# Group norm on VectorE, four buffers for s, h on GpSimd, and two tiles of the down projection side by side

**Trace summary.** How to read it: one execution, slowest core, us unless ns; L and a number is a source line. 1 busy time by engine, 2 the same in 40 slices (tenths; PEclk the granted TensorE clock), 3 DMA queues, 4 the chain that set the end, 5 groups by cost and what they waited for, 6 DMA issues and landing times.

```text
span 1035.3 us, 10777 instructions; the slowest of 8 cores (1021.5 to 1035.3 us)
## 1 busy us (share of the span) xinstructions
PE 746.1 (72%) x3266; PEld 331.0 (32%) x3266; DVE 844.1 (82%) x668; ACT 659.7 (64%) x560; POOL 202.3 (20%) x183
## 2 busy tenths in 40 slices
PE   0000064988888790079999998888888997999996
PEld 0000021433333340023565443333333333444443
DVE  4899899989899999999769999999999999342222
ACT  6774796778787775976547777776667766211110
POOL 3211001011111000001103333433333434221010
PEclk9999986777778885568889999999999999999999
DMA  9862455333333009989786655555655557799771
GB/s 217 181 173 82 112 135 124 45 32 31 31 31 29 3 1 231 280 242 290 219 178 159 158 153 155 160 162 158 167 163 144 145 138 195 215 319 311 244 253 62
DMA packets 210010, 158.63 MB, mean 153 GB/s; under 512 B 178960, under 2 KB 178960, under 8 KB 209952
## 3 DMA queue, kind: packets, MB, share of 16 engines
q1 hardware_dynamic: 172688, 109.87, 41.8%
q0 software_dynamic: 37264, 48.07, 18.5%
HBM read 92.37 MB, written 36.70 MB: 125 GB/s over the span
## 4 chain that ended last, share of the span: by engine, by line
DVE 40%; PE 32%; issue 16%; ACT 6%; DMA 3%; SPq 2%; DVEq 1%; ACTq 0%; POOL 0%; POOLq 0%
PE P L1078 14%; PE P L493 12%; DVE QO L1006 10%; DVE AM L984 9%; PE P L885 5%; DVE RA L996 4%; DVE am L404 2%; DVE SA L990 2%; DVE mC L427 2%; DVE xt L411 1%; SPq L812 1%; ACT xt L301 1%; DVE At L620 1%; ACT RG L541 1%; DVE mix_k L431 1%
## 5 line engine op out<-in xcount | busy, mean ns | idle before, releaser
L902 PE MATMUL P<-wT,xqT 128*128 128x512 bf16 (+1 forms) x1536 | 312.1, 363 | 37.2 <-ACT sE L949 27.9
L902 PEld LDWEIGHTS P<-wT,xqT 128*128 128x128 bf16 x1536 | 149.0, 98 | 200.5 <-issue 53.2
L493 PE MATMUL P<-mix_k,wk 128*128 128x512 bf16 x256 | 77.7, 478 | 159.8 <-DVE mix_k L431 130.9
L927 ACT ACTIVATE XB<-XB,big 128x2048 f32<-128x2048 uint16 (+2 forms) x58 | 111.0, 1914 | 97.5 <-DVE XB L998 97.5
L1078 PE MATMUL P<-wdT,hqT 128*128 128x512 bf16 x704 | 154.8, 383 | 5.3 <-DMA wdT<-QO 4.4
L1006 DVE SCALAR_TENSOR_TENSOR QO<-QU,SA 128x2048 bf16<-128x2048 bf16 (+2 forms) x58 | 130.8, 2255 | 7.3 <-ACT QU L932 7.1
L984 DVE TENSOR_REDUCE AM<-XB 128x128 f32<-128x2048 f32 (+2 forms) x58 | 125.8, 2169 | 8.8 <-DMA XB<-wd 8.7
L998 DVE SCALAR_TENSOR_TENSOR XB<-XB,RA 128x2048 f32<-128x2048 f32 (+2 forms) x58 | 126.6, 2182 | 6.1
L853 POOL TENSOR_TENSOR XB<-GS,sE 128x1024 f32<-128x1024 f32 x42 | 99.8, 2376 | 124.6 <-DVE QO L1006 100.7
L932 ACT ACTIVATE QU<-XB,nbig 128x2048 uint16<-128x2048 f32 (+2 forms) x58 | 111.0, 1914 | 8.7 <-DVE QO L1006 0.4
L1097 DVE TENSOR_TENSOR YO<-FS,sL 128x1024 f32<-128x1024 f32 x16 | 19.6, 1225 | 97.8 <-ACT FS L1089 68.4
(11 more groups left out here) (116 smaller groups left out, 924.1 us busy)
## 6 DMA issues: line engine op xcount, KB each, us to landing
XB<-wg SPq DMA_DIRECT2D x22, 512.0 KB, 3.9
XB<-wu SPq DMA_DIRECT2D x22, 512.0 KB, 4.3
hqT_d<-HT POOLq DMA_DIRECT2D x44, 256.0 KB, 2.8
hqT<-hqT_d SPq DMA_DIRECT2D x12, 704.0 KB, 7.1
xt<-x SPq DMA_DIRECT2D x16, 512.0 KB, 6.1
s_d<-sE POOLq DMA_DIRECT2D x16, 512.0 KB, 6.5
XB<-wd SPq DMA_DIRECT2D x16, 512.0 KB, 5.0
xL<-x SPq DMA_DIRECT2D x16, 512.0 KB, 7.4
```

The lines of the kernel that those rows point to most:

```text
L493: last = pe.matmul(ps[:, p_off + 512 * q:p_off + 512 * (q + 1)], wch[w][c % 2][:, 128 * j:128 * (j + 1)], mix[w][:, S * j + t_off + 512 * ...
L902: last = pe.matmul(ps[:, 1024 * g + w * a:1024 * g + w * (a + 1)], xqT[:, D * (ti + a) + 128 * j:D * (ti + a) + 128 * (j + 1)], wT[n % 3][ ...
L927: act.activation(XB[q % 4][:, 0:NW[q]], XB[q % 4][:, :].bitcast(U16)[:, 1:2 * NW[q]:2], AF.Identity, bias=big[:, 0:1], scale=UP).then_inc( ...
```

**Timings so far.**

| what | value |
|---|---|
| time, median of 3 runs | 1034.12 us (1033.08 to 1036.55) |
| the profiled execution's own time | 1036.36 us |
| its span, slowest of 8 cores (core 1) | 1035.3 us (others 1021.5 to 1032.4) |
| busy over the span: TensorE, VectorE, ScalarE, GpSimd | 72%, 82%, 64%, 20% |
| period of a job on VectorE, 421.5 to 503.3 us | 8.18 us (ten jobs) |
| share of the DMA engines, core 1, 405 to 450 us | 1.04 |
| granted TensorE clock, core 1: 450 to 530, 530 to 880, 880 to 1035 us | 0.81, 1.00, 0.97 |

**Reference program.**

```python
# per batch element: xn = layernorm(x), shape 2048 x 1024
xr, xk, xv = mixes of xn with xn shifted by one token
r, k, v = xr @ W_r.T, xk @ W_k.T, xv @ W_v.T
wkv = recurrence over the tokens of (k, v), 16 heads x 64
rwkv = sigmoid(r) * wkv
normed = (rwkv - mean) * rsqrt(var + eps) * gamma + beta   # mean, var: one per head, over all tokens
s = normed @ W_o.T

def fp4_linear(x, w):     # q: blocks of 16 along the last axis,
    return q(x) @ q(w).T  # scaled by absmax/6, rounded to 0 .5 1 1.5 2 3 4 6
gate, up = fp4_linear(xn, w_gate), fp4_linear(xn, w_up)    # 2816 columns each
h = silu(gate) * up
out = x + s * silu(fp4_linear(h, w_down))
```

**Change tried.** The group norm's eight pieces are applied by `tensor_scalar` on VectorE, ahead of the scaling of job 1, where ScalarE's `activation` applied them between its roundings; `project(0)` now waits for one piece at a time. The moved tiles of s use four buffers, `sE` and `GS`, where they used two, and ScalarE moves them two by two from round 2 on, not from round 6 on. GpSimd multiplies silu(gate) with up for all 44 units, where VectorE did so for the first two. ScalarE does the silu of unit u + 3, not u + 2, ahead of the rounding of unit u. In the down projection the first 16 steps of tiles 0 and 1 stand ahead of the wait for the last block of w_down, where those of tile 0 alone did.

```diff
--- before.py
+++ after.py
@@ -367,10 +367,9 @@
         act.activation(grs[:, :], gln[:, :], AF.Exp, scale=-0.5).then_inc(grs_ready, 1)
 
     def normed(c):
-        act.wait_ge(bia_ready, 1)
-        act.wait_ge(rw_squared, NH)
-        act.activation(nrm[:, S * c:S * (c + 1)], nrm[:, S * c:S * (c + 1)], AF.Identity,
-                       bias=bia[:, c:c + 1], scale=scl[:, c:c + 1]).then_inc(nrm_ready, 1)
+        vec.wait_ge(bia_ready, 1)
+        vec.tensor_scalar(nrm[:, S * c:S * (c + 1)], nrm[:, S * c:S * (c + 1)], scl[:, c:c + 1], bia[:, c:c + 1],
+                          OP.mult, OP.add).then_inc(nrm_ready, 1)
 
     def vec_R():
         def moments(p):
@@ -694,6 +693,7 @@
     GS = [sb(f"GS{b}", [128, 1024]) for b in range(2)]
     sE = [sb(f"sE{b}", [128, D]) for b in range(2)]
     US = sE
+    sR = sE + GS
 
 
     LEAD = 20
@@ -732,29 +732,13 @@
     wo_in = sem("wo_in")
     s_done = sem("s_done")
     s_moved = sem("s_moved")
-    s_out = [sem("s_out0"), sem("s_out1")]
+    s_out = [sem(f"s_out{b}") for b in range(4)]
     xqT_in = sem("xqT_in")
     xb_in = [sem(f"xb_in{b}") for b in range(4)]
     gateup_done = sem("gateup_done")
     silu_ready = sem("silu_ready")
     up_ready = sem("up_ready")
-    h_ready = sem("h_ready")
     hp_ready = sem("hp_ready")
-    VH = 2
-
-
-    def h_free(eng, u):
-        if u < VH:
-            eng.wait_ge(h_ready, u + 1)
-        else:
-            eng.wait_ge(hp_ready, u - VH + 1)
-
-    def up_free(eng, u):
-        if u < VH:
-            eng.wait_ge(h_ready, u + 1)
-        else:
-            eng.wait_ge(up_ready, u - VH + 1)
-
     absmax_ready = sem("absmax_ready")
     scale_ready = sem("scale_ready")
     rinv_ready = sem("rinv_ready")
@@ -842,12 +826,12 @@
                        woT_h.ap().rearrange("(c p) d -> p c d", p=128)).then_inc(wo_in, 16)
         for i in range(NT):
             pool.wait_ge(s_moved, i + 1)
-            pool.dma_start(s_d.ap()[128 * i:128 * (i + 1), :], sE[i % 2][:, :]).then_inc(s_out[i % 2], 16)
-
-        for u in range(VH, NU):
+            pool.dma_start(s_d.ap()[128 * i:128 * (i + 1), :], sR[i % 4][:, :]).then_inc(s_out[i % 4], 16)
+
+        for u in range(NU):
             q = q_of_unit[u]
             pool.wait_ge(silu_ready, u + 1)
-            pool.wait_ge(up_ready, u - VH + 1)
+            pool.wait_ge(up_ready, u + 1)
             pool.wait_ge(rounded, q - 3)
             pool.wait_ge(q_ready, q - 2)
             pool.tensor_tensor(XB[q % 4][:, 0:1024], GS[u % 2][:, :], US[u % 2][:, :],
@@ -881,6 +865,8 @@
         if i >= 2:
             pe.wait_ge(s_moved, i - 1)
         for c in range(NCh):
+            if i == 0:
+                pe.wait_ge(nrm_ready, c + 1)
             for q in range(2):
                 last = pe.matmul(P0[:, off + 512 * q:off + 512 * (q + 1)],
                                  nrm[:, S * c + 128 * i:S * c + 128 * (i + 1)],
@@ -893,7 +879,7 @@
         ps = PS[(u + 1) % 2]
         if u >= 2:
             pe.wait_ge(silu_ready, u - 1)
-            up_free(pe, u - 2)
+            pe.wait_ge(up_ready, u - 1)
         if ti == 0:
             landed(pe, last_w_job[n])
         for a in range(1024 // w):
@@ -909,7 +895,6 @@
         pe.wait_ge(gst_ready, 2)
         pe.matmul(P1[:, 0:2 * NCh], blk[:, :], gst[:, :], start=True, stop=True).then_inc(heads_summed, 1)
         pe.wait_ge(wo_in, 16)
-        pe.wait_ge(nrm_ready, NCh)
         for i in range(10):
             project(i)
         pe.wait_ge(xqT_in, 16)
@@ -934,51 +919,38 @@
 
         def move_s(i):
             act.wait_ge(s_done, i + 1)
-            if i >= 2:
-                act.wait_ge(s_out[i % 2], 16 * (i // 2))
-            act.copy(sE[i % 2][:, :], P0[:, D * (i % 2):D * (i % 2 + 1)]).then_inc(s_moved, 1)
+            if i >= 4:
+                act.wait_ge(s_out[i % 4], 16 * (i // 4))
+            act.copy(sR[i % 4][:, :], P0[:, D * (i % 2):D * (i % 2 + 1)]).then_inc(s_moved, 1)
 
         def silu(u):
             act.wait_ge(gateup_done, u + 1)
+            if u == 0:
+                for b in range(4):
+                    act.wait_ge(s_out[b], 16 * (NT // 4))
             if u >= 2:
-                h_free(act, u - 2)
+                act.wait_ge(hp_ready, u - 1)
             act.activation(GS[u % 2][:, :], PS[(u + 1) % 2][:, 0:1024], AF.Silu).then_inc(silu_ready, 1)
-            if u >= VH:
-                act.wait_ge(s_out[0], 16 * (NT // 2))
-                act.wait_ge(s_out[1], 16 * (NT // 2))
-                act.copy(US[u % 2][:, :], PS[(u + 1) % 2][:, 1024:2048]).then_inc(up_ready, 1)
+            act.copy(US[u % 2][:, :], PS[(u + 1) % 2][:, 1024:2048]).then_inc(up_ready, 1)
 
         head_rstd()
-        rounds(0)
-        for q in range(1, 5):
-            normed(2 * q - 2)
-            normed(2 * q - 1)
+        for q in range(NLEAD):
+            if 2 <= q < 2 + NT // 2:
+                move_s(2 * (q - 2))
+                move_s(2 * (q - 2) + 1)
+            if q >= NLEAD - 3:
+                silu(q - (NLEAD - 3))
             rounds(q)
-        rounds(5)
-        for q in range(6, NLEAD):
-            if q == 11:
-                silu(0)
-            for i in (2 * (q - 6), 2 * (q - 6) + 1):
-                move_s(i)
-            rounds(q)
-        silu(1)
         for u in range(NU):
-            if u + 2 < NU:
-                silu(u + 2)
+            if u + 3 < NU:
+                silu(u + 3)
             rounds(q_of_unit[u])
 
     def vec_G():
         def maxima(q):
             u = unit_of_job[q]
-            if u is not None and u >= VH:
-                vec.wait_ge(hp_ready, u - VH + 1)
-            elif u is not None:
-                vec.wait_ge(silu_ready, u + 1)
-                if q >= 4:
-                    vec.wait_ge(rounded, q - 3)
-                vec.tensor_mul(XB[q % 4][:, 0:1024], GS[u % 2][:, :],
-                               PS[(u + 1) % 2][:, 1024:2048]).then_inc(h_ready, 1)
-                vec.wait_ge(h_ready, u + 1)
+            if u is not None:
+                vec.wait_ge(hp_ready, u + 1)
             vec.wait_ge(xb_in[q % 4], xb_count[q])
             nb = NW[q] // 16
             vec.tensor_reduce(AM[q % 2][:, 0:nb], blocks(XB[q % 4], 0, nb), AX.X, OP.max,
@@ -1014,6 +986,8 @@
         maxima(1)
         scales(1)
         head_scales()
+        for c in range(NCh):
+            normed(c)
         scaled(1)
         products(0)
         for q in range(2, NJ):
@@ -1044,8 +1018,8 @@
 
     def pool_D():
         pool.wait_ge(gateup_done, NU)
-        pool.wait_ge(s_out[0], 16 * NT // 2)
-        pool.wait_ge(s_out[1], 16 * NT // 2)
+        for b in range(4):
+            pool.wait_ge(s_out[b], 16 * (NT // 4))
         for i in range(NT + 2):
             if i < NT:
                 if i >= 3:
@@ -1057,28 +1031,33 @@
                 pool.dma_start(out_h.ap()[128 * k:128 * (k + 1), :], YO[k % 3][:, :]).then_inc(y_out[k % 3], 16)
 
     def pe_D():
+        def down(i, n0, n1):
+            ps, off = PS[(i // 2 + 1) % 2], D * (i % 2)
+            for n in range(n0, n1):
+                for q in range(2):
+                    last = pe.matmul(ps[:, off + 512 * q:off + 512 * (q + 1)], hqT[i % 4][:, 128 * n:128 * (n + 1)],
+                                     wdT[:, D * n + 512 * q:D * n + 512 * (q + 1)],
+                                     start=(n == 0), stop=(n == NNC - 1))
+            return last
+
         pe.wait_ge(silu_ready, NU - 1)
-        up_free(pe, NU - 2)
+        pe.wait_ge(up_ready, NU - 1)
         landed(pe, mid_d_job)
-        for i in range(NT):
-            ps, off = PS[(i // 2 + 1) % 2], D * (i % 2)
+        for i in range(2):
+            pe.wait_ge(hq_early[i], 16)
+            down(i, 0, 16)
+        landed(pe, last_d_job)
+        for i in range(2):
+            down(i, 16, NNC).then_inc(down_done, 1)
+        pe.wait_ge(silu_ready, NU)
+        pe.wait_ge(up_ready, NU)
+        for i in range(2, NT):
             if i < 4:
                 pe.wait_ge(hq_early[i], 16)
             else:
                 pe.wait_ge(hq_in[i % 4], 16 * (i // 4))
-            if i == 2:
-                pe.wait_ge(silu_ready, NU)
-                up_free(pe, NU - 1)
-            if i >= 4:
                 pe.wait_ge(f_ready, i - 3)
-            for n in range(NNC):
-                if i == 0 and n == 16:
-                    landed(pe, last_d_job)
-                for q in range(2):
-                    last = pe.matmul(ps[:, off + 512 * q:off + 512 * (q + 1)], hqT[i % 4][:, 128 * n:128 * (n + 1)],
-                                     wdT[:, D * n + 512 * q:D * n + 512 * (q + 1)],
-                                     start=(n == 0), stop=(n == NNC - 1))
-            last.then_inc(down_done, 1)
+            down(i, 0, NNC).then_inc(down_done, 1)
 
     def act_D():
         for i in range(NT):
```

**Effect.** New time over old: 0.989, so faster.

| | before | after |
|---|---|---|
| time, median of 5 runs | 1034.12 us (1032.09 to 1040.36) | 1023.13 us (1020.01 to 1027.17) |
| ratio to before, 95% interval | 1 | 0.989 (0.9847 to 0.9933) |
| span of the profiled execution, slowest core | 1035.3 us (core 1) | 1022.0 us (core 4) |

The changed kernel is faster by 11 us. Some executions of a kernel run slow, over 1.5% above its fastest or with one die at a lower granted clock, and all ratios and mean spans of this document leave them out. Where the 11 us went is read from the trace of each core in three stretches: up to the start of the first quantization job, from there to the start of VectorE's last product (the middle stage), and from there to the start of the last matmul. The medians over the eight cores went from 402.5 to 401.8 us, from 482.7 to 475.2 us, and from 134.2 to 131.6 us.

The account below looks back on a forecast made before the run. VectorE was taken to bound the kernel from 406 us until the down projection, then TensorE: 6.0 - 8.7 - 0.6 - 2.4 = -5.7 us, and -4.4 us, together -10 us, from 1034.1 to 1024 us; range 1016 to 1031 us.

Parts of the forecast that it names:

- both of VectorE's waits: VectorE's losses from 406 us until the down projection: 5.6 us for ScalarE and 8.7 us for wd loads.
- The projection ends early, which removes the wait for wd.: Projection of s starts some 27 us earlier, ends near 500 us, before the first wd store: 8.7 us off VectorE's wait.
- The norm costs VectorE 6.0 us.: Eight norm pieces moved to VectorE, at 0.75 us each, add 6.0 us to the bounding engine.
- ScalarE's wait mostly stays.: VectorE's 5.6 us wait for ScalarE's moves of s: about 5 us kept, 0.6 taken off.
- Two multiplications less save 2.4 us.: Two multiplications going from VectorE to GpSimd take 2.4 us off VectorE.
- The second tile fills the hole in the down projection: 4.4 us off.: TensorE's 4.4 us wait for the last wd block in tile 0, filled by tile 1's first 16 steps, about 7 us.
- The rival that transfers come late: Weight loads reach VectorE late, say by 14 us, as s stores begin at 405 to 450 us: about 1038 us; slower, 0.05.

**Why the prediction was right, and where its terms were off.**

The forecast was 1024 us, and 1023.1 us were measured. The main cause of the gain is that the projection of s now ends before the first store of a w_down block, which needs the projection's memory. Before, VectorE waited on every core for a load behind that store, 6.8 us in the mean; now it does so on none. With nothing changed but those stores held back, the first by some 10 us, VectorE waited there 5.1 us again, and the kernel stood at 0.9981 of before, against 0.9903; the mean span of a core was 5.3 us longer, half of the gain of 10.4 us. This wait is the largest term, but it is not the net gain, since the norm on VectorE is its price: the norm and the four buffers together shortened the mean span by 2.2 us, h on GpSimd for all units with the silu order by 4.7 us, and the two tiles of the down projection side by side by 3.6 us.

The range, 1016 to 1031 us, was wider than the words put to it: half of the 10 us is 1029 us, and both of VectorE's waits removed in full is 1019 us.

**The projection ends early, which removes the wait for wd.** Forecast: 8.7 us off, by the row of the slowest core. Right in kind, and on core 1 the projection starts 28 us earlier and ends at 494 us, close to the 27 and 500 us forecast. In size the wait behind the store was 6.8 us in the mean of the cores, and all waits for w_down together fell by 6.0 us, from 7.1 to 1.1. The norm does not do it alone. With it alone on VectorE the kernel took 1040.7 us (1.0087 of before): the projection was held up by ScalarE's moves for 37 us, where the norm had held it up for 36. With the early moves into four buffers added, the mean span of a core fell by 8.6 us. The buffers and early moves without the norm on VectorE were not run, so whether they would do it alone is open.

**The norm costs VectorE 6.0 us.** The pieces took 0.81 us each, not the 0.75 of the scaling with one factor that the forecast took over, so 6.5 us; the kernel with this part alone had a mean span longer by 6.4 us.

**ScalarE's wait mostly stays.** Forecast: 5 of 5.6 us stay, since a unit of gate-up stands among the tiles of s. On cores 0 and 1 of the profiled execution it did, 5.5 and 5.4 us. Over all cores the wait fell from 5.9 to 3.1 us, and to 1.6 us in every kernel with the early moves that was profiled later. The forecast took the slowest core, whose projection ran at a lower clock (0.81 granted), for all of them: after the change the wait was 3.4 to 5.5 us on the four cores with 0.81 granted from 450 to 500 us, and 1.6 us on the four with 0.97 to 1.00.

**Two multiplications less save 2.4 us.** This term was too small: going from the kernel with norm and buffers to the changed kernel without the two tiles gave 4.7 us of mean span. The silu order is not behind it, for with silu two units ahead the changed kernel was as fast (0.9894 against 0.9903). A job with the multiplication took 9.6 us against 8.2, so each costs 1.4 us with its gaps, not 1.2. Most of the rest is a collision where GpSimd took over. It is seen in VectorE's and GpSimd's timelines of core 1 with norm and buffers alone, and then in the same two of the changed kernel without the two tiles, where GpSimd does all units:

```profile
525.55 0.23 DVE L987 TENSOR_SCALAR SA<-AM 128x128 f32<-128x128 f32 x1
...
535.12 1.93 DVE L987 TENSOR_SCALAR SA<-AM 128x128 f32<-128x128 f32 x1
...
545.01 0.29 DVE L987 TENSOR_SCALAR SA<-AM 128x128 f32<-128x128 f32 x1
```

```profile
534.61 2.36 POOL L853 TENSOR_TENSOR XB<-GS,sE 128x1024 f32<-128x1024 f32 x1 [46.33 <-ACT sE L951]
```

```profile
533.18 0.29 DVE L962 TENSOR_SCALAR SA<-AM 128x128 f32<-128x128 f32 x1
```

```profile
531.02 2.36 POOL L837 TENSOR_TENSOR XB<-GS,sE 128x1024 f32<-128x1024 f32 x1 [5.88 <-DVE QO L978]
```

GpSimd's multiplication ran from 534.6 to 537.0 us, and VectorE's short scale step, 0.23 us while GpSimd is not multiplying, lasted 1.93 us, to the end of it. The Trainium skill (GPSIMD Engine Reference, Specifications) says that GpSimd shares its SBUF interfaces with VectorE and that some VectorE instructions contend with it. The trace agrees, with 1.93 us against 0.23. Over the eight cores that one step took 0.42 to 2.43 us, 1.4 us in the mean, so the collision is worth about 1.1 us of the 4.7. Where GpSimd does all units, its multiplication runs beside VectorE's block maxima and ends 0.2 us into the scale step (533.38 us against 533.18), which then takes 0.29 us. In the kernel before, the step took 0.34 to 1.33 us at the same place, so against that kernel the collision was worth only some 0.3 us; 0.8 us of the 4.7 only won back what the norm and the buffers had brought in. Against the kernel before, the two multiplications were by these rows worth some 3.1 us (2.8 and 0.3), not 2.4.

**The second tile fills the hole in the down projection: 4.4 us off.** Right in kind. With the down projection tile by tile again and all else changed, four of eight cores waited 3.5 to 9.0 us for the last w_down block; with the two tiles, two cores waited 0.9 and 1.8. In mean spans the part is worth 2.6 to 3.6 us, less than the slowest core's row said, because not every core had the hole: before, five of eight had it, 3.3 to 11.2 us.

**The rival that transfers come late** was priced at 14 us for a slower kernel. It acts, at a smaller size. Waits of VectorE for weight loads ahead of the first w_down store came to 0.4 us in the mean of the cores before the change, to 1.6 us in the profiled execution after it, and to 4.5 us when the changed kernel was profiled again. On core 4, the slowest core of the first execution after the change, it was 7.1 us. SyncE's queue of that core shows it; two transposing stores took up to 11.2 us of the queue where those of core 1 took 2.6 to 5.9, and the loads stand behind them:

```profile
456.42 9.78 SPq L796 DMA_TRANSPOSE wT<-QO  x2
466.30 0.53 SPq L782 DMA_DIRECT2D XB<-wg  x1
...
484.97 11.23 SPq L796 DMA_TRANSPOSE wT<-QO  x2
496.30 1.23 SPq L785 DMA_DIRECT2D XB<-wd  x2
```

The errors ran in both directions: the wait for w_down and the hole were taken too large, since one core's rows stood for all, and what ScalarE's wait and the move to GpSimd would give too small. That the sum of 10 us came so near to 11 is in part luck, because these errors cancelled.

**What to carry to other kernels.**

When one engine is the bound, look for its few long waits and follow each back through the in-order queue in front of it; here a load of one tensor waited behind a store of another, which waited for a matmul that had nothing to do with either. Paying 6.5 us on the bounding engine alone was a loss; it was worth it only together with the second part, which let the freed engine run on, and even so the pair won 2.2 us. And where the time is that of the slowest of eight cores, read a wait on all cores before it goes into a sum: here the slowest core's rows overstated what two of the parts gave.

**What the hardware showed that was not expected.**

A GpSimd multiplication of 128 x 1024 stretched a VectorE instruction of 0.23 us to 1.93 us; it matters which instruction of the other engine it falls beside, since it ran beside the block maxima at no visible cost (2.28 us with it and without). VectorE's product of 128 x 1024, with two inputs in SBUF, took 3.39 us beside such a multiplication and 1.22 us without one (core 3 after the change, 855.5 and 862.3 us).

TensorE that was early for the down projection and waited 8.2 us showed a granted clock of 0.77 from 845 to 860 us, while with a wait of 1.0 us the same stretch showed 1.00; the 704 matmuls then took 153.7 us against 152.1. A reading of 1.00 is the level of 2.4 GHz, and 0.77 is a stretch at 1.2 and at 2.4 GHz: on the core that waited the clock was 1.00 up to the wait, 0.50 for the first matmuls behind it (853.6 to 856 us) and 1.00 again from 857 us. The Trainium skill (TensorE: Matmul & The Clock Gate, HAM oscillation) says of a matmul kernel that waits for a transfer before each tile that the array is throttled to half its clock in the wait and starts the next tile there. The trace agrees, with 0.50 behind the wait and 1.00 ahead of it.
